# Early-fusion block on one core: first tile centred ahead of the mask copies, a routing transpose moved, routing logits from four products in place of six

### Which function is being tuned?

```python
h = tok(x)                                  # 16 images: layernorm of 36 patches (768), W_proj, layernorm, + pos, cls
h = concatenate([h, txt], axis=1)           # (16, 114, 256)
h = h + attn(layernorm(h))                  # latent attention, 16 heads, causal
x = layernorm(h)
# ffn, 8 experts, I = 256
inh = sigmoid(x @ Wr / temperature)         # (.., 8)
in_zone = (inh >= GOLDEN_LOWER) & (inh <= GOLDEN_UPPER)
dist = abs(inh - GOLDEN_CENTER)
w = exp(-dist / 0.1) * in_zone
...                                         # where no expert is in the zone: the two largest of exp(-dist / 0.3)
w = w / clip(w.sum(-1), 1e-08)
e_out = (silu(x @ Wg[e]) * (x @ Wu[e])) @ Wd[e]      # for each expert e
out = h + sum over e of w[..., e] * e_out[e]
```

### Which lines change?

Four things. The block of ScalarE that copies masks comes behind the first tile's centring, its patches and the scaled weights. The high and low routing weights share one 128-column tile (columns 0 to 7 and 8 to 15), so each half of the tokens needs one product in each half of the contraction; the logits then come in two parts of eight rows, transposed together, which VectorE adds (the low weights now meet the low tokens too). The division by the temperature moves into the exponential's scale. The transpose of the second group's weights goes from ahead of gate and up of n = 7 to between its two halves.

```diff
-        wrh = sb(ctx, "wrh", [128, KT, 128], F32R)
-        wrl = sb(ctx, "wrl", [128, KT, 128], F32R)
+        wrs = sb(ctx, "wrs", [128, KT, 128], F32R)
+        wrh, wrl = wrs[:, :, 0:NE], wrs[:, :, NE:2 * NE]
...
-        lgT = sb(ctx, "lgT", [NE, TC])
+        lgT = sb(ctx, "lgT", [2 * NE, TC])
...
-            pool.memset(wrh[:, :, :].bitcast(F32), 0.0).then_inc(wr_cleared, 1)
-            pool.memset(wrl[:, :, :].bitcast(F32), 0.0).then_inc(wr_cleared, 1)
+            pool.memset(wrs[:, :, :].bitcast(F32), 0.0).then_inc(wr_cleared, 1)
...
+            act.wait_ge(mean_ready, 1)
+            act.activation(pn[:, :], praw[:, 0, :], ACT.Identity, bias=offset[0:TW, 0:1]).then_inc(pn_ready, 1)
+            patches_out(0)
+            act.wait_ge(column_in, 16)
+            act.wait_ge(wproj_in, 16)
+            for k in range(PT):
+                act.activation(wg[:, k, :], wproj[:, k, :], ACT.Identity, scale=column[:, k:k + 1]).then_inc(wg_ready, 1)
             act.wait_ge(ident_ready, 4)
             act.wait_ge(unit_set, 2)
             for i in range(NB):
...
                 act.copy(causal[strip(i), :], triangle[0][strip(i), strip(i)]).then_inc(unit_set, 1)
                 act.copy(causal_t[strip(i), :], triangle[1][strip(i), strip(i)]).then_inc(unit_set, 1)
-            act.wait_ge(mean_ready, 1)
-            act.activation(pn[:, :], praw[:, 0, :], ACT.Identity, bias=offset[0:TW, 0:1]).then_inc(pn_ready, 1)
-            patches_out(0)
-            act.wait_ge(column_in, 16)
-            act.wait_ge(wproj_in, 16)
-            for k in range(PT):
-                act.activation(wg[:, k, :], wproj[:, k, :], ACT.Identity, scale=column[:, k:k + 1]).then_inc(wg_ready, 1)
             patches_out(1)
...
-                act.copy(lgT[:, :], proj_b[0:NE, 0:TC]).then_inc(lgT_ready, 1)
+                act.copy(lgT[:, :], proj_b[0:2 * NE, 0:TC]).then_inc(lgT_ready, 1)
...
-                act.activation(rt[:, 1, at], rt[:, 0, at], ACT.Exp, scale=-1.0).then_inc(route_exp, 1)
+                act.activation(rt[:, 1, at], rt[:, 0, at], ACT.Exp, scale=temp[0:T, 1:2]).then_inc(route_exp, 1)
...
-                dve.tensor_scalar(grid(r, 0), routing_bank(r)[0:T, ROUTED_ROWS[r]], temp[0:T, 1:2], None, ALU.mult).then_inc(lg_ready, 1)
+                at = ROUTED_ROWS[r]
+                parts = routing_bank(r)[0:T, 2 * at.start:2 * at.stop].rearrange("p (i a e) -> p i a e", a=2, e=NE)
+                step.then(dve.tensor_copy(by_image(r, 1), parts[:, :, 1, :]))
+                dve.tensor_tensor(by_image(r, 0), parts[:, :, 0, :], by_image(r, 1), ALU.add).then_inc(lg_ready, 1)
...
                     step.then(dve.reciprocal(temp[:, 1:2], temp[:, 0:1]))
+                    step.then(dve.tensor_scalar(temp[:, 1:2], temp[:, 1:2], -1.0, None, ALU.mult))
...
                 for k in range(KT):
-                    last = three_pass(pe, proj_b[:, 0:TC], wrh[:, k, :], wrl[:, k, :], x2_chunk(x2h, k, c), x2_chunk(x2l, k, c),
-                                      k == 0, k == KT - 1)
+                    pe.matmul(proj_b[:, 0:TC], wrs[:, k, :], x2_chunk(x2h, k, c), start=(k == 0), stop=False)
+                    last = pe.matmul(proj_b[:, 0:TC], wrs[:, k, :], x2_chunk(x2l, k, c), start=False, stop=(k == KT - 1))
...
-                    at = (4 * c + m) * NE
-                    last = pe.transpose(routing_bank(0 if c == 0 else 1)[0:T, at:at + NE], lgT[:, m * T:(m + 1) * T],
-                                        ident[0:NE, 0:NE])
+                    at = (4 * c + m) * 2 * NE
+                    last = pe.transpose(routing_bank(0 if c == 0 else 1)[0:T, at:at + 2 * NE], lgT[:, m * T:(m + 1) * T],
+                                        ident[0:2 * NE, 0:2 * NE])
...
                     for part in range(2):
                         last = half_product(n, m, part)
                     last.then_inc(gu_ps, 1)
+                    if n == 7 and m == 0:
+                        weights_back(1)
...
-                if n == 6:
-                    weights_back(1)
```

More of the change, by code:

```diff
@@ L825, in _ @@
             act.wait_ge(wr_in, 32)
-            act.wait_ge(wr_cleared, 2)
-            act.copy(wrh[:, :, 0:NE], wr_raw[:, :, :]).then_inc(wrh_ready, 1)
+            act.wait_ge(wr_cleared, 1)
+            act.copy(wrh, wr_raw[:, :, :]).then_inc(wrh_ready, 1)
             for n in range(1, NI):
@@ L1276, in _ @@
                     embedding_moments(5)
-                    dve.wait_ge(wr_cleared, 2)
+                    dve.wait_ge(wr_cleared, 1)
                     dve.wait_ge(wrh_ready, 1)
-                    dve.tensor_tensor(wrl[:, :, 0:NE], wr_raw[:, :, :], wrh[:, :, 0:NE].bitcast(F32),
-                                      ALU.subtract).then_inc(wr_ready, 1)
+                    dve.tensor_tensor(wrl, wr_raw[:, :, :], wrh.bitcast(F32), ALU.subtract).then_inc(wr_ready, 1)
                     step.then(dve.reciprocal(temp[:, 1:2], temp[:, 0:1]))
+                    step.then(dve.tensor_scalar(temp[:, 1:2], temp[:, 1:2], -1.0, None, ALU.mult))
                 if n in (5, 9):
```

### What does the profiler show before the change?

How to read it: one execution, slowest core, us unless ns; L and a number is a source line. 1 busy time by engine, 2 the same in 40 slices (tenths; PEclk the granted TensorE clock), 3 DMA queues, 4 the chain that set the end, 5 groups by cost and what they waited for, 6 DMA issues and landing times.

```text
span 420.2 us, 9071 instructions
## 1 busy us (share of the span) xinstructions
PE 386.6 (92%) x3612; PEld 336.4 (80%) x3612; DVE 249.5 (59%) x534; ACT 186.4 (44%) x318; POOL 154.4 (37%) x218
## 2 busy tenths in 40 slices
PE   2997988899998779999989999999999999999993
PEld 1776766787787667989978899989999999999982
DVE  4688767778767883568783354664444444444351
ACT  5534446657856555457522274323322233232230
POOL 3272215465254413656353132323324233332330
PEclk9999999999999999999999999999999999999998
DMA  7841000020221122231202021102221112021001
GB/s 201 220 127 61 12 3 16 14 76 3 78 76 38 43 78 47 46 97 44 101 0 47 22 64 49 32 17 46 46 67 24 44 22 46 22 68 45 23 2 44
DMA packets 14210, 22.21 MB, mean 53 GB/s; under 512 B 1887, under 2 KB 12331, under 8 KB 14040
## 3 DMA queue, kind: packets, MB, share of 16 engines
q1 hardware_dynamic: 14168, 21.63, 18.9%
HBM read 19.09 MB, written 1.93 MB: 50 GB/s over the span
## 4 chain that ended last, share of the span: by engine, by line
PE 72%; DVE 13%; ACT 7%; issue 4%; POOL 2%; POOLq 0%; DVEq 0%; ACTq 0%
PE ring L91 12%; PE ring L92 12%; PE ring L93 12%; PE proj_a L91 4%; PE proj_a L93 4%; PE proj_a L92 4%; ACT probs L772 3%; PE trans L91 3%; DVE mx L1083 3%; PE trans L92 3%; PE trans L93 3%; PE ring L1559 2%; PE psY L1572 2%; PE ring L1529 2%; DVE stats L945 1%
## 5 line engine op out<-in xcount | busy, mean ns | idle before, releaser
L662 POOL TENSOR_TENSOR hf<-sg,wu 128x456 f32<-128x456 f32 x64 | 74.6, 1172 | 145.1 <-DVE wu L1305 105.2
L91 PE MATMUL ring<-x2h,expert_w_hi 128*128 128x456 f32 x252 | 93.0, 369 | 0.4 <-DVE wu L1305 0.4
L92 PE MATMUL ring<-x2h,expert_w_lo 128*128 128x456 f32 x252 | 92.9, 368 | 0.0
L93 PE MATMUL ring<-x2l,expert_w_hi 128*128 128x456 f32 x252 | 92.3, 366 | 0.0
L1305 DVE TENSOR_TENSOR wu<-ring,wb 128x456 f32<-128x456 f32 x63 | 39.3, 631 | 79.1 <-PE ring L93 74.4
L888 ACT ACTIVATE sg<-ring 128x456 f32<-128x456 f32 x63 | 34.5, 551 | 107.5 <-PE ring L93 107.5
L1312 DVE TENSOR_TENSOR hl<-hf,hh 128x456 fp32r<-128x456 f32 x64 | 54.3, 853 | 25.5 <-ACT hh L895 23.2
L895 ACT CAST hh<-hf 128x456 fp32r<-128x456 f32 x64 | 36.2, 572 | 36.6 <-POOL hf L662 36.6
L91 PEld LDWEIGHTS ring<-x2h,expert_w_hi 128*128 128x128 f32 x252 | 47.3, 188 | 5.3 <-issue 0.5
L93 PEld LDWEIGHTS ring<-x2l,expert_w_hi 128*128 128x128 f32 x252 | 47.2, 187 | 4.8
L92 PEld LDWEIGHTS ring<-x2h,expert_w_lo 128*128 128x128 f32 x252 | 47.3, 188 | 4.4
(11 more groups left out here) (252 smaller groups left out, 693.8 us busy)
## 6 DMA issues: line engine op xcount, KB each, us to landing
wb<-routing_rows SPq DMA_DIRECT2D x32, 228.0 KB, 3.1
stage<-in_expert_weights SPq DMA_DIRECT2D x8, 768.0 KB, 4.3
out_tokens<-res SPq DMA_DIRECT2D x8, 228.0 KB
praw<-in_patches SPq DMA_DIRECT2D x5, 324.0 KB
h<-in_txt SPq DMA_DIRECT2D x2, 616.0 KB
raw<-in_attn_weights SPq DMA_DIRECT2D x1, 1024.0 KB, 14.1
wproj<-in_W_proj SPq DMA_DIRECT2D x1, 768.0 KB, 7.3
h<-emb SPq DMA_DIRECT2D x16, 36.0 KB
```

Of the source, the lines that this page charges most:

```text
L91: pe.matmul(out, whi, xhi, start=first, stop=False)
L92: pe.matmul(out, wlo, xhi, start=False, stop=False)
L93: return pe.matmul(out, whi, xlo, start=False, stop=last)
L662: pool.tensor_tensor(hf[m][:, :], sg[m][:, :], wu[m][:, :], ALU.mult).then_inc(hf_ready, 1)
```

### What were the times without the change?

| | before |
|---|---|
| time, median of 3 runs | 422.77 us (422.52 to 423.39) |
| profiled execution, its own time | 421.92 us |
| its span | 420.2 us |
| PE busy | 386.6 us (92%) |
| DVE busy | 249.5 us (59%) |
| ACT busy | 186.4 us (44%) |
| POOL busy | 154.4 us (37%) |
| PE busy from 225 to 285, 285 to 345, 345 to 405 us | 60.00 us each |
| PE busy from 165 to 225 us | 58.64 us |

### Did it help?

The edit hardly moved the run time (+0.32%).

| | before | after |
|---|---|---|
| time, median of 20 runs each | 422.60 us (421.61 to 423.81) | 423.77 us (422.12 to 426.01) |
| ratio of the times, with 95% interval | | 1.0032 (1.0017 to 1.0047) |
| profiled execution, its own time | 421.92 us | 422.86 us |
| its span | 420.2 us | 421.1 us |
| mean granted clock of TensorE over the span | 0.997 | 0.992 |

What follows compares the result with a forecast made beforehand. The prediction took TensorE to bound the routing products' stretches and VectorE to limit the gain at the start. Its terms, 0.2 + 1.6 - 0.2 = 1.6 us off 422.77, gave about 421.2 us, range 420.2 to 422.3.

Steps and rivals of the forecast that it cites:

- Start: First centred tile: starts about two microseconds earlier, but VectorE is the next limit, so about 0.2 us reach the path.
- The sum: Whole kernel: 0.2 + 1.6 - 0.2 = 1.6 us off 422.77, about 421.2 us.
- Routing products: Routing of four chunks, in stretches bound by TensorE: two products fewer per chunk, 0.41 us each, 1.6 us off.
- The moved transpose: Second group's transpose: gains nothing at its old place, costs some 0.2 us amid dense products; expert 8's rows not late.
- The doubled logits operation: VectorE's routing: one more small operation of some 0.2 us for each of three groups, which has slack.
- The strongest way to the slower side: Experts 3 to 6: VectorE paces, shifted start collides with GpSimd's splits, late transpose holds ScalarE; two or three hits, 424.0 us.

### Why was the prediction wrong?

The prediction was 421.2 us, 1.6 us less; measured were 423.77 us, 1.2 us more than 422.60. Below, "from expert 3 to the end" is the stretch from the first hf product (gate times up) of expert 3 to the last output transpose in a profiled execution: 224.20 us before, 225.18 us after.

**The main cause.** With two routing products fewer per chunk, TensorE reaches its wait for the routing weights of chunk 1, near 215 us, earlier, while VectorE, which computes them, comes no earlier. Idle time there grew from 1.00 + 0.37 us around a small transpose to 2.35 us, in one piece as the transpose had been moved. TensorE's granted clock then fell from full to half (2.4 to 1.2 GHz) for about 3.3 us, and products came 0.38 instead of 0.21 us apart. The price is 1.45 us: the twelve products behind the wait took 4.00 us in the changed kernel, and 2.55 us in the same kernel with nine transposes, whose results nobody reads, put into the wait. That filled kernel took 422.17 us, ratio 0.9976 (0.9960 to 0.9992) to the kernel before; the changed one 423.77 us, ratio 1.0032 (1.0017 to 1.0047).

The Trainium skill, in "TensorE: Matmul & The Clock Gate", section "What's actually happening", says that a gate passes either half or all of the array's clock pulses according to how busy TensorE has been, on a rhythm that the start of a kernel does not set. The traces agree with the two levels. That 19 of 20 executions of the changed kernel had a lowered mean clock and one did not is in line with such a rhythm; the rhythm itself no run here shows.

**Step by step.**

- *Start: 0.2 us off, as centring comes two microseconds earlier but VectorE is the next limit.* Right in kind, 0.13 us in the profiled execution (z at 15.97 for 16.10 us), but it did not last. By the exponentials of image 3 the changed kernel was 0.06 us behind (74.97 for 74.91 us): the temperature's new multiplication on VectorE (70.98 us, 0.15 us long) stood ahead of the maximum of image 3, for which TensorE then waited 0.68 us instead of 0.49. The sum put this operation at nothing; it cost 0.2 us. The projection weights, landing near 9 us, held TensorE as well, for 0.8 us here and up to 3.5 us in one execution of a variant. Their arrival scatters the total by more than this part is worth.
- *Routing products: 1.6 us off, 0.41 for each of four chunks, because TensorE bounds the stretch at each of them.* This step failed: only chunks 2 and 3 gave their share, and chunk 1 turned it into a loss. "TensorE is busy" held only for the windows from 225 us on. From the first routing product of chunk 2 (221.76 us before, 223.56 after) to the last output transpose (413.41 and 414.36) the time fell from 191.65 to 190.80 us, by 0.85. Chunk 0's 0.41 us showed in attention (0.05 us behind up to the exponentials of image 8, 0.39 us ahead at those of image 10) and had shrunk by those of image 11, 0.11 us ahead: the maximum of image 11 started at 129.77 us for 129.81 before, although TensorE's scores for it ended at 129.28 for 129.68; VectorE stood 0.63 us there. At expert 3 the lead was 0.03 us. Chunk 1's 0.41 us became idle time of TensorE, and that brought the clock down. The products alone, put into the kernel before, gave 423.91 us, ratio 1.0020 (1.0001 to 1.0040), with the clock at half in its trace.
- *The moved transpose gains nothing and costs 0.2 us amid dense products.* Right in kind and less in size: the move alone gave 422.86 us, ratio 0.9997 (0.9982 to 1.0012), and 0.08 us more from expert 3 to the end; there TensorE idled 1.61 us in one piece at full clock. With the move undone and everything else changed, the clock fell just the same (waits of 1.67 and 0.37 us, 225.14 us from expert 3 to the end, for 225.18 with the move). That kernel took 423.21 us, ratio 1.0008 (0.9989 to 1.0026), with a lowered mean clock in 9 of 12 executions, for 19 of 20 with the move; whether the one long piece makes the fall more frequent, these counts do not settle. The weights' copy at 221.28 instead of 219.58 us made no engine wait for the rows of expert 8 in the profiled execution.
- *The doubled logits operation has slack.* For chunk 0 it had: the 0.39 us ahead at image 10 stand behind it. But VectorE later stood 0.35 us ahead of the wu product (up times routing weights) of expert 4, where it had gone straight on before, and was 0.2 us late from there to the wait. All profiled kernels with the new logits had this 0.35 us but the one with two extra products in chunk 1. What VectorE waited for stays open: the trace names its own operation before, and at image 11 scores that had ended 0.49 us earlier. The 0.2 us add to the long wait.
- *The strongest way to the slower side was named as collisions of VectorE with GpSimd and a held ScalarE.* The sign was there, the mechanism was not: small operations of VectorE took 1.2 to 1.3 us beside GpSimd's splitting of weights before and after alike. That agrees with the Trainium skill, "SBUF — State Buffer", section "SBUF: two separate sides", where the two engines are said to share a port pair that one holds for a whole instruction; a VectorE operation with two operands took 0.20 us alone (209.18) and 1.33 us (209.85) beside GpSimd's.

The balance of the profiled executions, from expert 3 on: +0.25 us up to the first product behind the wait (VectorE late), +1.58 from there to the first routing product of chunk 2 (1.45 of half clock, the rest the transpose, which now stands there), -0.85 from there to the end (four products) = +0.98, measured 225.18 - 224.20 = +0.98 us.

**What stays open.** Which of the two, TensorE 0.48 us earlier (22.41 for 22.89 us from expert 3 to its last small transposes ahead of the wait) or VectorE 0.24 us later, is enough to bring the clock down. Two extra products in chunk 1 removed both: waits of 1.03 to 1.07 us, full clock and 223.4 us from expert 3 to the end in three traces. But that kernel's timed executions had a median of 424.43 us, ratio 1.0022 (0.9996 to 1.0048), and nine of 12 a lowered mean clock. Two of the three traces came to expert 3 1.5 and 2.1 us later than the third (191.67 and 192.25 for 190.16 us); where the clock fell in the nine, no trace shows. So that the fall comes from the shorter products is shown by putting them alone into the kernel before, and its price by filling the wait; that giving chunk 1 its two products back takes the loss away is seen in the traces, and not in the times.

### What carries over to other kernels?

Before taking work from TensorE, look at its next wait for another engine: what is saved ahead of it turns into idle time, and if the idle time grows long enough, the products behind it pay at half clock more than was saved. Put the saving behind the wait, shorten the other engine's chain (here the small routing operations beside GpSimd's splits), or fill the wait; of these only filling was tried here, and 1 us of idle transposes was worth 1.5 us. Read the granted clock by window behind every wait of a size like those here (1.4 us in all before, 2.35 after), and compare stretches from a common event when the start scatters.

### What did the runs show of the hardware that was not expected?

- What TensorE did before its clock fell: waits of 1.67 and 0.37 us around a transpose of 0.27 us with the move undone, 1.69 and 0.37 us with the four products alone in the kernel before, 2.35 us in one piece in the changed kernel. After 1.00 and 0.37 us (the kernel before), 0.81 and 0.37 us (the wait filled), 1.03 to 1.07 and 0.37 us (two products more in chunk 1), or 1.61 us in one piece (the move alone) it did not fall in the traces.
- The clock did not always fall at the end of the wait: with the transpose put back, products ran at full spacing from 217.28 to 218.01 us and at half clock after it; in the changed kernel it was low from the first product on.
- Nine idle transposes moved a kernel with more instructions from the slower to the faster side of the kernel before (ratios 1.0032 and 0.9976), and took 1.46 us off by the traces.
